# Moving the next block's layer norm ahead of 32 DMA issues on ScalarE's queue

**Profiler page.** The page is one execution under the profiler, slowest core; times in us unless marked ns, Lnnn a source line. Parts: engine busy times, 40 slices in busy tenths (PEclk is TensorE's granted clock), DMA queues, the critical chain, the costliest instruction groups (busy, mean ns, idle before and its releaser), DMA issues.

```text
span 4302.0 us, 47261 instructions; the slowest of 8 cores (4259.8 to 4302.0 us)
## 1 busy us (share of the span) xinstructions
PE 3357.4 (78%) x16592; PEld 1830.9 (43%) x16592; DVE 1028.9 (24%) x2190; ACT 583.0 (14%) x1190; POOL 76.8 (2%) x148
## 2 busy tenths in 40 slices
PE   3565756565666667568999969999879999899998
PEld 1353635353544445353444434444434444344443
DVE  2121122222212121232222241222331222312222
ACT  1120112120202020211111011001110111110000
POOL 0000000000000000000000000000000000000000
PEclk7767776868686777768999979999889999799998
DMA  4424263545446372722222232222323222322232
GB/s 131 132 83 135 79 197 119 188 136 183 159 147 196 113 230 99 253 70 79 93 93 79 96 120 79 93 104 93 103 84 103 99 88 83 113 79 88 95 105 95
DMA packets 185940, 506.82 MB, mean 118 GB/s; under 512 B 50392, under 2 KB 66904, under 8 KB 185696
## 3 DMA queue, kind: packets, MB, share of 16 engines
q1 hardware_dynamic: 121840, 415.69, 29.6%
q0 software_dynamic: 20736, 75.51, 4.3%
q10 hardware_dynamic: 43136, 12.59, 1.8%
HBM read 411.44 MB, written 75.50 MB: 113 GB/s over the span
## 4 chain that ended last, share of the span: by engine, by line
PE 66%; DMA 14%; DVE 6%; issue 5%; ACTq 4%; ACT 4%; SPq 0%; DVEq 0%; POOLq 0%; POOL 0%
PE p L286 57%; ACTq L461 4%; PE p L572 3%; PE p L554 3%; DMA wb<-sqk 3%; DMA wbig<-sproj 2%; DMA ARB<-sv 2%; DMA sup_s<-ARB 2%; PE p L331 1%; DMA sdn_s<-ARB 1%; DVE ARB L264 1%; PE p L887 1%; DMA ssup<-ARB 1%; ACT AR L565 1%; ACT ARB L260 1%
## 5 line engine op out<-in xcount | busy, mean ns | idle before, releaser
L286 PE MATMUL p<-ARB,wb 128*128 128x512 bf16 (+1 forms) x7680 | 1512.3, 364 | 524.6 <-DMA wb<-sqk 214.9
L286 PEld LDWEIGHTS p<-ARB,wb 128*128 128x128 bf16 x7680 | 806.7, 106 | 1244.1 <-issue 651.8
L286 PE MATMUL p<-ARB,wbig 128*128 128x512 bf16 (+1 forms) x6144 | 1213.5, 361 | 90.1 <-DMA wbig<-sproj 34.7
L286 PEld LDWEIGHTS p<-ARB,wbig 128*128 128x128 bf16 x6144 | 612.4, 100 | 688.6 <-issue 124.9
L913 ACT ACTIVATE AR<-AR 128x512 f32<-128x512 f32 x128 | 80.8, 632 | 1196.5 <-DVE AR L908 1196.5
L286 PE MATMUL p<-ARB 128*128 128x512 bf16 x768 | 188.2, 402 | 55.7 <-DMA ARB<-sv 41.0
L949 DVE TENSOR_TENSOR AR<-p,AR 128x512 f32<-128x512 f32 x128 | 88.6, 692 | 528.3 <-PE p L286 510.4
L264 DVE TENSOR_TENSOR ARB<-AR,ARB 128x1024 bf16<-128x1024 f32 x96 | 117.7, 1226 | 352.9 <-ACT ARB L260 352.6
L572 PE MATMUL p<-AR 128*128 128x65 f32 x512 | 124.2, 422 | 78.4 <-ACT AR L565 78.4
L908 DVE TENSOR_SCALAR AR<-p 128x512 f32<-128x512 f32 x128 | 88.6, 692 | 352.0 <-PE p L286 352.0
L572 PEld LDWEIGHTS p<-AR 128*128 128x128 f32 x512 | 114.1, 328 | 95.2 <-issue 95.2
(11 more groups left out here) (88 smaller groups left out, 1122.4 us busy)
## 6 DMA issues: line engine op xcount, KB each, us to landing
wb<-sup_s SPq DMA_DIRECT2D x128, 512.0 KB, 4.2
wbig<-sdn_s SPq DMA_DIRECT2D x128, 512.0 KB, 3.5
wb<-sqk SPq DMA_DIRECT2D x112, 512.0 KB, 7.7
wb<-ssup SPq DMA_DIRECT2D x64, 512.0 KB, 4.6
wbig<-ssdn SPq DMA_DIRECT2D x64, 512.0 KB, 3.8
ARB<-sv SPq DMA_DIRECT2D x56, 512.0 KB, 3.9
wbig<-sproj SPq DMA_DIRECT2D x56, 512.0 KB, 4.1
AR<-wup SPq DMA_DIRECT2D x32, 512.0 KB, 6.6
```

The costliest lines, as they stand in the source:

```text
L286: E.matmul(psum_ap, wa, xa_, start=(first_flag and i == 0), stop=(stop_flag and i == 2)),
```

**Timings so far.**

| | before |
|---|---|
| time, median of 2 runs | 4304.25 us (4302.22 to 4306.29) |
| the profiled execution, its time | 4303.55 us |
| its span, slowest core (core 5) | 4302.0 us |
| spans of the 8 cores | 4259.8 to 4302.0 us |
| TensorE busy | 3357.4 us (78%) |
| VectorE busy | 1028.9 us (24%) |
| ScalarE busy | 583.0 us (14%) |
| share of the chain that ended last: PE, line 286 | 57% |
| share of that chain: ScalarE's queue, line 461 | 4% |

**Reference program.**

```python
xn = _layernorm(x, axis=-1)
x = x + attn_ref(xn, w_qkv, w_proj, b_proj) + ffn_ref(xn, gate, up, down, shared_up, shared_down)

# attn_ref: x is (2, 8192, 1024); 16 heads of 64
qkv = (x @ w_qkv.T).reshape(b, n, 3, H, HD)
q, k, v = (qkv[:, :, 0], qkv[:, :, 1], qkv[:, :, 2])
attn = jnp.einsum('bnhd,bngd->bnhg', q, k) * scale
attn = jax.nn.softmax(attn, axis=-1)
o = jnp.einsum('bnhg,bngd->bnhd', attn, v)
o = jnp.swapaxes(o, 1, 2).reshape(b, n, d)
return o @ w_proj.T + b_proj
```

**Change tried.** The call that emits the next block's layer norm (two loads of x on SyncE, statistics and the scaling on VectorE, Ln and Exp on ScalarE) now stands before the 32 DMA issues instead of behind them. The 32 issues are on ScalarE's queue only, so the order of the other queues is as before; on ScalarE's the two Ln and two Exp now precede the issues.

```diff
@@ -451,6 +451,7 @@
                                       pv4[tsub * 2 + vc][:, 0:512]), "S", 1)
                     pv4_last[tsub * 2 + vc] = tv
             t_vev = tv
+            lns_next = att_prep_ln(a + 1) if a + 1 < NA else None
             W("scalar", t_vev, v_ones, last["v_pv"])
             t_vpv = {}
             for g in range(16):
@@ -468,8 +469,6 @@
                                        sem, 16)
             t_vpv = (t_vpv["PV"], t_vpv["PV2"])
             last["v_tok"] = t_vpv[0]
-
-            lns_next = att_prep_ln(a + 1) if a + 1 < NA else None
 
             t_shift = {"q": None, "k": None}
             t_evac_qk = None
```

**Outcome.** The kernel now needs 0.5% less time.

The changed kernel's time is 0.995 of the time before, 95% interval 0.9936 to 0.9965: on 4304.25 us that is 21.5 us less, between 15 and 28. The profiled execution took 4283.54 us. The plain median of all 22 executions of the changed kernel is 4477.71 us (before: 4398.6 us over 21); in many executions of either kernel the cores of one die ran at a lower clock whatever the code, and the ratio leaves those out.

What follows compares the result with a forecast made beforehand. The prediction took TensorE, where the change acts, to be bound by a chain through two in-order queues, VectorE's and ScalarE's. Sum: 4304.25 - 21.2 - 3 + 4 = 4284 us, range 4274 to 4298.

Steps and rivals of the forecast that it cites:

- The mechanism: Block 1: full PSUM banks wait for VectorE, which waits in the norm for ScalarE's Ln behind 32 DMA issues, 21.10 us.
- the base of the sum: Whole kernel: 4304.25 us, the time before the change from which the prediction subtracted its gains.
- the 4 us that were to come back in block 1: Block 1: weight loads must share the DMA engines with the V rearrangement; estimate 0 to 6 us, 4 in the sum.
- The 3 us for blocks 2 to 6: Blocks 2 to 6: stall stays behind the first split's cast; 0.6 us each gained, cast no longer competing with the norm.
- the main term: Block 1: first bank empty at about 375.7 instead of 396.9, so TensorE resumes 21.2 us earlier.
- Block 0 and block 7 give nothing: Block 0 is held by the same kind of cast, block 7 has no norm; both 0.
- Late loads of x could delay all 32 issues and lead to about 4330 us: Case for slower: 5 us lost in each of six blocks, block 1's gain lost to crowded loads; about 4330 us.

**What the prediction had right, and the step that failed.**

The forecast was 4284 us (4274 to 4298), 20.25 us less than the kernel before. The mechanism held, and on 4304.25 us the measured ratio of 0.995 gives 4282.7 us. The cause is the one forecast: **the gain is one stall of about 21 us in one block, block 1.** An attention block projects Q and K in 16 column blocks of 24 matmuls through two PSUM banks, the first eight of which VectorE empties. Before, VectorE stood in the next layer norm waiting for ScalarE's Ln, which stood behind 32 DMA issues (21.10 us); the two PSUM banks were full and TensorE idled 22.80 us. With the norm ahead of the issues that wait was 1.26 us, and block 1, mean of eight cores, went from 190.7 to 169.7 us. With the norm moved in block 1 alone the ratio to the kernel before was 0.9942; with it moved in every block but that one, 1.0003; with 16 of the 32 issues ahead of it, block 1 gained 11.3 us.

**The step that failed is the base of the sum.** The prediction took 4304.25 us, the median of two executions, as the kernel's time, subtracted from it, and gave a range of 4274 to 4298 that allowed for errors in the terms of the change only. Over 21 executions the kernel before had a median of 4398.6 us (4302.22 to 4762.2); the 22 of the changed kernel had one of 4477.71 us (4278.1 to 4732.5), 180 us above the range. The prediction put the spread of a kernel's executions at nothing. The change is not what makes it, since both kernels show it. So 4284 us is a forecast of the ratio, and of the executions near the base, and as such it came out.

**Of the terms of the change, one was mis-sized:** the 4 us that were to come back in block 1. Net, nothing came back (second point below): block 1 became 21.0 us shorter where the sum has 21.2 - 4 = 17.2. The 3 us for blocks 2 to 6 can't be told from nothing. The interval of the ratio, 15 to 28 us less, is too wide to tell the sum's 20.25 us from 21.5, so its closeness confirms the main term and not the small ones.

Point by point:

- *Block 1 resumes 21.2 us earlier.* Right: on core 5 it resumes at 375.63 instead of 397.06 us; counted from the start of the first two column blocks (368.97 and 368.86) that is 21.5 us earlier.
- *Up to 6 us, taken as 4, come back through weight loads that no longer arrive during the stall.* Net, too large. Part of it is there: TensorE's wait before the ninth column block grew from 7.86 to 10.06 us. But something on the other side was left out of the sum, the clock. The windows of block 1 show it (columns: stretch, its us, busy us of PE, PEld, DVE, ACT and POOL, granted clock of TensorE as a share, DMA share, GB/s). Before; the first line is the stall, then six column blocks, the wait, eight column blocks with the first two transposes:

```profile
374.26:397.06 22.80, 0.00 (x1) 0.04 (x2) 4.36 (x11) 0.81 (x4) 0.00 (x0) 0.55 0.57 69
397.06:414.63 17.57, 17.57 (x144) 14.79 (x144) 4.95 (x12) 0.00 (x0) 0.00 (x0) 0.90 0.19 61
414.63:422.49 7.86, 0.00 (x1) 0.03 (x1) 0.84 (x2) 0.00 (x0) 0.00 (x0) 0.69 0.70 187
422.49:446.22 23.73, 23.73 (x194) 20.20 (x195) 0.00 (x0) 5.14 (x14) 0.00 (x0) 0.89 0.52 182
```

After:

```profile
374.37:375.63 1.26, 0.00 (x2) 0.03 (x1) 1.20 (x4) 0.00 (x0) 0.00 (x0) 1.00 0.48 124
375.63:391.51 15.88, 15.88 (x144) 13.99 (x144) 4.95 (x12) 0.00 (x0) 0.00 (x0) 1.00 0.75 145
391.51:401.57 10.06, 0.00 (x1) 0.04 (x2) 0.84 (x2) 0.00 (x0) 0.00 (x0) 0.66 0.84 175
401.57:424.33 22.76, 22.76 (x194) 19.79 (x195) 0.00 (x0) 5.13 (x14) 0.00 (x0) 0.93 0.56 189
```

  In the stall the granted clock averaged 0.55, and the 144 matmuls behind it had 0.90 and took 17.57 us. Finer windows of the kernel before (inside the stall, the first 10 matmuls behind it, the last 107 of the 144) show the two levels, 1.2 GHz (0.50) and 2.4 GHz (1.00):

```profile
380.00:386.00 6.00, 0.00 (x0) 0.00 (x0) 0.00 (x0) 0.00 (x0) 0.00 (x0) 0.50 0.75 57
397.06:399.00 1.94, 1.94 (x10) 1.35 (x11) 0.73 (x2) 0.00 (x0) 0.00 (x0) 0.50 0.00 0
403.00:414.63 11.63, 11.63 (x107) 10.19 (x104) 3.38 (x8) 0.00 (x0) 0.00 (x0) 1.00 0.25 85
```

  Without the stall all 144 ran at 1.00, in 15.88 us. So 2.20 us went to the later wait, and 1.69 us (17.57 - 15.88) came back in these matmuls and 0.97 us (23.73 - 22.76) in those of the next eight column blocks, where the granted clock rose from 0.89 to 0.93. With the 21.54 us of the stall itself (22.80 - 1.26) that makes 22.0 us, and this core's block 1 became 21.8 us shorter (192.7 to 170.9); the mean of the eight is 21.0. The Trainium skill ("TensorE: Matmul & The Clock Gate", "What's actually happening") says that TensorE's clock is gated to half rate when it has been idle; the granted clock of 0.50 in these windows agrees.
- *In blocks 2 to 6 the stall stays, because the first weight split's cast is also behind the issues, and gives 0.6 us each.* A weight split is a load, a cast on ScalarE, a subtraction on VectorE and a store, and the loads of the next weights wait for it. That the stall stays is shown: in block 4 on core 5 the third column block now waits 1.23 instead of 22.39 us, but the fourth 25.52 instead of 2.68 us; with all splits moved to the last eight column blocks, putting the norm ahead brought 21.6 us in each of these blocks too; with the splits in place and the norm moved in every block but block 1, blocks 2 to 6 took 1142.6 us in sum, against 1138.5 before. The 0.6 us is seen as an order of events: the first split's subtraction on VectorE begins 29.80 us after the V copies before and 29.13 after (means over five blocks and eight cores), 3.4 us over five blocks. Whether this reaches the end stays open: those blocks were 2.7 us shorter after the change, but 4.1 longer with block 1 left out of it, so single executions scatter by more.
- *Block 0 and block 7 give nothing.* Right within 1 us: they were 0.4 and 0.7 us longer.
- *Late loads of x could delay all 32 issues and lead to about 4330 us.* The worry was right in kind and far too large in size. On core 5 in block 5 the x load is what VectorE waits for, and ScalarE then waits for VectorE:

```profile
1218.07 2.06 ACT L449 COPY AR<-p 128x512 f32<-128x512 f32 x4 [56.46 <-PE p L286]
1218.70 0.69 DVE L295 BATCH_NORM_STATS2 stats<-AR 128x6 f32<-128x512 f32 x1 [27.22 <-DMA AR<-x_att]
...
1220.66 0.20 ACT L309 ACTIVATE rstd<-rstd 128x1 f32<-128x1 f32 x1 [0.54 <-DVE rstd L305]
```

  The statistics take place under ScalarE's own V copies (2.06 us), so 0.54 us of delay remains. Over all cores and the seven moved norms of this execution the first Ln began 1.9 to 3.4 us after the V copies, so no late load cost the issues more than 1.5 us.

**What to carry to other kernels.**

When an engine waits for a tiny result, look at what stands ahead of that result in its producer's queue: here a 0.20 us Ln sat behind 21 us of DMA issues that don't count as busy time. Before adding up the gain over all repetitions, look in each kind of repetition for a second item stuck behind the same issues: in five of the seven blocks whose norm moved, the stall was only renamed. If the total of waits falls at one releaser and rises by nearly the same at another (here 126.9 us gone, 115.8 back), look for a blocker that both have in common; here it was the same 32 issues. And before forecasting a time, take the base and its spread from more than two executions.

**What the runs showed of the hardware.**

Issuing is dear for the small DMAs that rearrange V: each of the 256 on ScalarE's queue held it for 0.62 us at least, 32 of them for 20.9 to 27.2 us in the runs above, although each moves only 32 KB; the load of 512 KB of weights issued from SyncE at 1023.85 us in block 4 of the changed kernel held its queue for 0.33 us. Whether the strided pattern or the queue makes the difference, no run shows. The Trainium skill ("DMA: Bandwidth & Descriptors", "Issuing engines are not separate DMA queues") says that the time to initiate a DMA "is usually small relative to the DMA itself". The traces give no time to landing for these 256, so they don't test that comparison; small or not, the time to initiate them set the length of the stall.

Placing the splits in the last eight column blocks cost 106 us in blocks 2 to 6 (1138.5 to 1244.1) with the norm behind the issues, and with the norm ahead of them all of that was gone (1136.2). In that last run, in block 4 of core 3, the last issue ended at 1028.6 us and the first cast of a split began only at 1040.69, right behind ScalarE's first copies of K, so there the issues no longer hold the splits; TensorE waited 12.18, 11.11 and 4.76 us for weights in the last eight column blocks. After the 11.11 us the clock was at its lower level: a column block's 24 matmuls took 5.28 us at a granted clock of 0.50, against 2.78 us at 1.00. Why each of these blocks needs about 227 us with the norm ahead, wherever the splits stand, no run took apart.
